# Two banks for the tokens-times-keys product, a bank of its own for the key sum, and a new order of the work around them

### What does this kernel compute?

```python
# attention, after a layernorm over channels
Q = feature_map(to_heads(conv1x1(x, wq, bq)))      # elu + 1
K = feature_map(to_heads(conv1x1(x, wk, bk)))
V = to_heads(conv1x1(x, wv, bv)) / L
KV = jnp.einsum('bhld,bhlv->bhdv', K, V)
Z = 1.0 / (jnp.einsum('bhld,bhd->bhl', Q, K.sum(axis=-2)) + EPS)
out = jnp.einsum('bhld,bhdv,bhl->bhlv', Q, KV, Z) * L
x = x + conv1x1(out, wo, bo)
# experts, after a layernorm over channels of each token
gate_logits = jax.nn.softmax(x @ W_gate + b_gate, axis=-1)
thresholds = jax.nn.sigmoid(x @ W_thr + b_thr) * MAX_THRESHOLD
weights = (gate_logits - thresholds) * (gate_logits >= thresholds)   # then divided by their sum
results = jnp.einsum('etf,te->tf', ex_out, weights)  # ex_out = x @ W_exp + b_exp
```

### What was edited?

The sum of tokens times keys goes into two banks (6 and 5), one per half of the channels, instead of two halves of bank 6. ScalarE copies each half when that half is complete. The key sum goes to bank 4, and TensorE no longer waits for the copy before it; `form_mix`, which writes bank 4, waits for VectorE's reading of the key sum. Both means of the projection weights use bank 4 in turn. The value product goes by channel halves in its outer loop. On TensorE, pair 1's queries are projected in one call, and pair 2's in two, one on each side of `form_mix`. On GpSimd low pieces 3 and 5 are added (they were VectorE's), and all four of its pieces come earlier. ScalarE forms the means of the output weights ahead of the copies, and the output weights are loaded ahead of the third group of experts. The order on ScalarE and VectorE changes in several places.

```diff
-DVE_PIECES = (0, 1, 2, 3, 4, 5)
+DVE_PIECES = (0, 1, 2, 4)
...
-        turn_banks = banks[4:6]
+        p_wmean = banks[4]
         p_o, p_tq = banks[4], banks[5]
-        p_xk, p_kv = banks[6], banks[7]
+        xk_banks = (banks[6], banks[5])
+        p_kv = banks[7]
...
-        p_ksum = banks[6][:, C:2 * C]
+        p_ksum = banks[4][:, 0:C]
...
+            sp.dma_start(wo_raw[:, :, :], wo).then_inc(ld_wo, 16)
             load_experts(2)
-            sp.dma_start(wo_raw[:, :, :], wo).then_inc(ld_wo, 16)
             load_experts(3)
...
             fold_keys()
+            experts_low(3)
             dot_queries(1)
+            experts_low(5)
+            experts_low(6)
+            experts_low(7)
             scale_tokens(0)
             scale_queries(1)
-            gp.wait_ge(qz_dve, 1)
-            experts_low(6)
-            experts_low(7)
             scale_tokens(1)
...
             def products_out():
-                act.wait_ge(keys_added, PAIRS)
-                act.activation(xk[:, :], p_xk[:, :], ACT.Copy).then_inc(xk_set, 1)
+                for c in range(K2):
+                    act.wait_ge(keys_added, c + 1)
+                    act.activation(xk[:, c * C:(c + 1) * C], xk_banks[c][:, 0:C], ACT.Copy).then_inc(xk_set, 1)
...
+            keys_exp(3)
             queries_exp(0)
-            keys_exp(3)
             experts_high(0)
             experts_high(1)
             experts_high(2)
+            queries_exp(1)
             experts_high(3)
             experts_high(4)
-            queries_exp(1)
+            output_weight_means()
             products_out()
             key_sums_out()
             output_weights()
             experts_high(5)
+            mix_out()
             experts_high(6)
-            mix_out()
             queries_out(0)
             mix_high()
+            experts_high(7)
             token_power(0)
             tokens_high(0)
             queries_exp(2)
             token_power(1)
             gate_exp(0)
-            experts_high(7)
...
+            queries_map(0)
+            queries_in(1)
             experts_low(0)
-            queries_in(1)
-            queries_map(0)
+            experts_low(1)
             queries_map(1)
-            experts_low(1)
             experts_low(2)
-            experts_low(3)
+            experts_low(4)
             input_means()
             dot_queries(0)
+            mask_kv()
             denominator_sums(0)
-            mask_kv()
             invert_denominators(0)
             scale_queries(0)
-            experts_low(4)
             denominator_sums(1)
             queries_in(2)
+            invert_denominators(1)
             mix_low()
             residual(0)
-            experts_low(5)
-            invert_denominators(1)
             tokens_low(0)
+            residual(1)
             queries_in(3)
-            residual(1)
             gate_logits(0)
...
                     for c in range(K2):
-                        last = pe.matmul(p_xk[:, c * C:(c + 1) * C], n1[:, t, half(c)], k_o[:, t],
-                                         start=t == 0 and c == 0, stop=t == TILES - 1, skip_group_check=True)
-                last.then_inc(keys_added, 1)
+                        last = pe.matmul(xk_banks[c][:, 0:C], n1[:, t, half(c)], k_o[:, t], start=t == 0, stop=t == TILES - 1)
+                        if t == TILES - 1:
+                            last.then_inc(keys_added, 1)
...
             def sum_keys():
                 pe.wait_ge(k_fold_set, 1)
                 pe.wait_ge(ones_set, 2)
-                pe.wait_ge(xk_set, 1)
                 pe.matmul(p_ksum, ones[:, :], k_fold[:, :], start=True, stop=True).then_inc(ksum_done, 1)
...
             def form_kv():
-                pe.wait_ge(xk_set, 1)
                 pe.wait_ge(ld_wv, 16)
-                for v in range(K2):
-                    for c in range(K2):
+                for c in range(K2):
+                    pe.wait_ge(xk_set, c + 1)
+                    for v in range(K2):
...
             def form_mix():
+                pe.wait_ge(q_dot_dve, 1)
                 pe.wait_ge(kv_set, 1)
...
-            project_queries(1, 1)
-            project_queries(1, 1, 1)
+            project_queries(1)
...
-            project_queries(2)
+            project_queries(2, 1)
             form_mix()
+            project_queries(2, 1, 1)
             turn_queries(0)
             project_queries(3, 1)
```

More of the change, by code:

```diff
@@ L438, in other_biases, with output_weight_means @@
                 act.activation(b_og[:, :], p_bog[:, 0:C + E + 1], ACT.Copy).then_inc(bias_set, 1)
-            def output_weights():
+            def output_weight_means():
                 act.wait_ge(ld_wo, 16)
@@ L445, in output_weights @@
                                    accum_out=wo_c[:, k, C:C + 1]).then_inc(wo_mean, 1)
+            def output_weights():
                 for k in range(K2):
@@ L614, in weights_in @@
                 for k in range(K2):
-                    dve.tensor_tensor(kq_w[n][:, k], turn_banks[n][:, 0:C], wkq_t[:, n, k], ALU.add).then_inc(w_set_in, 1)
+                    dve.tensor_tensor(kq_w[n][:, k], p_wmean[:, 0:C], wkq_t[:, n, k], ALU.add).then_inc(w_set_in, 1)
             def biases_low():
@@ L912, in weight_means @@
                 pe.wait_ge(w_pair_set, n + 1)
-                pe.matmul(turn_banks[n][:, 0:C], cen_n[:, :], w_pair[:, n], start=True, stop=True).then_inc(w_mean_done, 1)
+                pe.matmul(p_wmean[:, 0:C], cen_n[:, :], w_pair[:, n], start=True, stop=True).then_inc(w_mean_done, 1)
             def project(t, n, to, signal):
```

### What did one profiled run look like?

How to read it: one execution, slowest core, us unless ns; L and a number is a source line. 1 busy time by engine, 2 the same in 40 slices (tenths; PEclk the granted TensorE clock), 3 DMA queues, 4 the chain that set the end, 5 groups by cost and what they waited for, 6 DMA issues and landing times.

```text
span 92.8 us, 1694 instructions; the slowest of 8 cores (92.0 to 92.8 us)
## 1 busy us (share of the span) xinstructions
PE 87.6 (94%) x470; PEld 74.8 (81%) x470; DVE 70.5 (76%) x231; ACT 44.1 (47%) x130; POOL 57.1 (62%) x117
## 2 busy tenths in 40 slices
PE   5899999999979999999999999999999999999960
PEld 5657888888668888889888889789889789788850
DVE  1026799769769889989799789795887786889870
ACT  3121549969368745760663281454183254372200
POOL 6402878969323009893479999789929638649600
PEclk9999999999999999999999999999999999999999
DMA  1999998981000000000000100101000101001011
GB/s 23 277 224 297 292 265 237 322 315 55 0 7 4 4 0 0 0 4 0 0 0 7 56 0 0 56 4 60 4 0 1 56 0 52 4 0 56 7 56 60
DMA packets 4093, 6.51 MB, mean 70 GB/s; under 512 B 402, under 2 KB 1523, under 8 KB 4084
## 3 DMA queue, kind: packets, MB, share of 16 engines
q1 hardware_dynamic: 4080, 6.40, 22.5%
q10 hardware_dynamic: 4, 0.00, 0.1%
HBM read 5.36 MB, written 1.05 MB: 69 GB/s over the span
## 4 chain that ended last, share of the span: by engine, by line
PE 92%; DMA 3%; issue 1%; ACT 1%; DVE 1%; DVEq 0%
PE bank L892 70%; PE bank L941 7%; DMA b_pad<-in_b_rows 3%; PE bank L909 3%; PE bank L1013 2%; PE bank L986 2%; PE bank L913 1%; PE bank L1080 1%; PE bank L924 1%; PE bank L956 1%; PE bank L971 1%; PE bank L1068 1%; PE bank L949 1%; PE bank L963 1%; ACT xk L487 1%
## 5 line engine op out<-in xcount | busy, mean ns | idle before, releaser
L892 PE MATMUL bank<-we_hi,n_hi 128*128 128x512 f32 (+2 forms) x82 | 22.7, 358 | 0.0
L892 PE MATMUL bank<-we_hi,n_lo 128*128 128x512 f32 (+2 forms) x82 | 21.7, 346 | 0.0
L892 PE MATMUL bank<-we_lo,n_hi 128*128 128x512 f32 (+2 forms) x82 | 21.7, 345 | 0.0
L892 PEld LDWEIGHTS bank<-we_lo,n_hi 128*128 128x128 f32 x82 | 14.2, 188 | 2.0
L892 PEld LDWEIGHTS bank<-we_hi,n_lo 128*128 128x128 f32 x82 | 14.1, 188 | 2.1
L771 DVE SCALAR_TENSOR_TENSOR acc<-bank,w_scale,acc 128x256 f32<-128x256 f32 x28 | 13.5, 481 | 0.9 <-PE bank L892 0.3
L892 PEld LDWEIGHTS bank<-we_hi,n_hi 128*128 128x128 f32 x82 | 13.2, 190 | 1.1
L508 ACT ACTIVATE square<-x 128x256 f32<-128x256 f32 x8 | 3.3, 418 | 13.7 <-DVE x L708 13.7
L377 POOL TENSOR_TENSOR triple<-bias_sum,x_in 128x256 f32<-128x256 f32 x7 | 5.2, 737 | 5.2 <-ACT x_in L546 5.1
L892 PE MATMUL bank<-q_w,x_in 128*128 128x256 f32 x32 | 7.7, 382 | 0.0
L513 ACT ACTIVATE n_hi<-bank 128x256 fp32r<-128x256 f32 x8 | 3.1, 385 | 9.2 <-PE bank L1013 9.2
(11 more groups left out here) (130 smaller groups left out, 193.2 us busy)
## 6 DMA issues: line engine op xcount, KB each, us to landing
we_raw<-in_w_gated SPq DMA_DIRECT2D x3, 512.0 KB, 11.7
x_in<-in_x_cm SPq DMA_DIRECT2D x4, 256.0 KB, 6.2
x_tok<-in_x_tm SPq DMA_DIRECT2D x4, 256.0 KB, 6.8
out_x<-y SPq DMA_DIRECT2D x8, 128.0 KB, 1.7
we_raw<-in_w_gated SPq DMA_DIRECT2D x1, 522.0 KB, 10.1
wkq_t<-in_wk SPq DMA_DIRECT2D x1, 256.0 KB, 4.2
wkq_t<-in_wq SPq DMA_DIRECT2D x1, 256.0 KB, 6.8
wv_t<-in_wv SPq DMA_DIRECT2D x1, 256.0 KB, 8.2
```

Of the source, the lines that this page charges most:

```text
L892: m = pe.matmul(to, a, b, start=first and n == 0, stop=last and n == len(terms) - 1)
```

### How long did it take before?

| | us |
|---|---|
| time, median of 3 runs (lowest to highest) | 94.54 (94.21 to 95.06) |
| the profiled execution's own time | 94.71 |
| its span, slowest core (all cores) | 92.8 (92.0 to 92.8) |
| busy on it: TensorE matmul | 87.6 (94%) |
| VectorE | 70.5 (76%) |
| GpSimd | 57.1 (62%) |
| ScalarE | 44.1 (47%) |
| DMA: mean over the span | 70 GB/s, most of it in the first 23 us |

### Faster or slower?

The kernel now needs 0.58% less time.

The change makes the kernel a little faster: 94.44 us before and 94.00 us after (medians of 13 executions each), ratio 0.9942 with a 95% interval of 0.992 to 0.9963. That is 0.55 us (0.35 to 0.76), half of what was forecast, and inside the forecast range.

What follows compares the result with a forecast made beforehand. The prediction took the kernel as bound by TensorE (PE 92% of the span). The hole closing by 1.0 to 1.15 us, less 0.1 for a later first gate, was to give 93.4 us, range 92.9 to 94.1.

Steps and rivals of the forecast that it cites:

- The hole closes by 1.0 to 1.15 us: Between key products' end and queries' projection, 2.95 us holding 1.77 of work: some 1.15 us waiting, nearly all to go.
- ScalarE has the means of the output weights done in its idle time, and the copies come in time: Ahead of the copies: about 0.8 us of means fit in 1.53 us idle; first half ready about when key sum ends.
- the other outcome that the prediction named: ScalarE begins the halves only near 26.2 and the gate's delay stalls the first token: 95.3 us; slower given 0.05.
- Mask, mix and turning move up in step: Behind the closed hole: these steps were to come earlier along with it; no separate size given.
- The low pieces on GpSimd are ready before their products: Low pieces put on GpSimd were to be done before the products that need them; no size given.
- TensorE is saturated behind, so the gain reaches the end: Behind the changed place PE has no slack, so the gain should reach the kernel's end, less 0.1.
- The 0.1 that had been set aside for a later first gate on VectorE: At the first gate on VectorE: its later start was to take 0.1 us off the gain.

Runs made afterwards that it cites:

- the banks alone: The kernel before with only the change's banks, copies and their waits, all orders and low pieces as before; 104.60 against 105.68 us, ratio 0.9902.

### Why was the prediction right or wrong?

The main cause of the measured outcome: the change closes the hole behind the tokens-times-keys products (the time in which TensorE waited for ScalarE's copies) as forecast, and by bringing the key sum forward it makes GpSimd's dot product of queries and key sum (that of pair 1) start while VectorE still has the token means to do, a small operation of 8 columns. VectorE is stopped until GpSimd is done (1.24 us for an operation that took 0.22), its own dot product (that of pair 0) and the mask come late, and TensorE waits 0.53 us ahead of the mix, the product with the output weights. With nothing else changed than that the means were moved behind the scaling of pair 0's queries, that wait is gone, and the median span of the cores at full clock falls from 91.65 to 91.2 us. On cores with a granted clock of 0.81, where the two operations don't meet, the unmoved change gains 1.38 us, or 1.3% (104.20 against 105.58 us).

Point by point:

- The hole closes by 1.0 to 1.15 us: right. From the start of the projection of pair 3's keys to the end of the value bias, behind which pair 2's queries follow, it took 13.34 us before (28.38 less 15.04) and 12.32 after (26.63 less 14.31), 1.02 less.
- ScalarE has the means of the output weights done in its idle time, and the copies come in time: right. It was idle for 0.46 us ahead of the copies; the other outcome that the prediction named, copies begun too late and 95.3 us, did not come.
- "Mask, mix and turning move up in step": this is the step that failed. The mask moved up less than TensorE did, as VectorE was held by GpSimd. The price was 0.53 us of waiting, and the four instructions of the mix behind it took 1.11 us in the chain of waits where they had taken 0.87 in the kernel before. Of 1.02 us only 0.23 were left at the turned queries.
- The low pieces on GpSimd are ready before their products: right; no product waited for one. That they could slow VectorE was not asked: VectorE's own low pieces, 0.68 to 0.70 us each before, took up to 1.43 beside GpSimd's work.
- TensorE is saturated behind, so the gain reaches the end: right. What was won at the turned queries came through: behind them the kernel took 0.37 us less in the median of 8 cores, which the 0.36 of the next point account for. The 0.1 that had been set aside for a later first gate on VectorE did not show.
- Not foreseen at all: the end of the kernel is 0.36 us shorter, ahead of VectorE's last operation (0.40 to 0.04 us of issue). It came with the two low pieces taken from VectorE: with both put back the 0.40 us were there again on all 8 cores. Without it the time would have been near 94.4 us, so it is luck that the time fell inside the forecast range of 92.9 to 94.1.

The sum itself was not kept to: 1.0 to 1.15 us less 0.1, taken from 94.54, give 93.5 to 93.6 us and not 93.4. The 1.1 us that 93.4 stands for were too large by about 0.87 us at their place (1.1 less 0.23), and 0.36 us came elsewhere; together 0.59, where 0.55 (0.35 to 0.76) were measured.

The hold between the engines could have been suspected: the Trainium skill ("SBUF — State Buffer", "Who interferes with whom") says that VectorE and GpSimd share one pair of SBUF ports, that a VectorE operation in a two-port mode, which a `tensor_scalar` can enter, contends with GpSimd for it, and that whichever issues first keeps the pair for its whole instruction while the other stands still. The Trainium skill says there as well that a VectorE operation with at most one input in SBUF, outside the two-port modes, is free of it. The traces agree in both parts: four small `tensor_scalar` operations that ran beside one of GpSimd's ended 0.03 us behind it, and VectorE's dot product that reads one side from PSUM took 0.67 us beside GpSimd's. In which mode an operation ran, no trace here shows.

What stays open: what fills the 0.40 us ahead of the last operation. Only its link with the two pieces was shown. The Trainium skill ("Runtime: NRT & Kernel Launch", "Instruction fetch mechanics") says that instructions are fetched in blocks and that crossing into a new block is mostly hidden; no run here shows whether that is the cause. In none of the 24 traced cores with the 0.40 us does a packet of the instruction queues move during them. Nor was the kernel tried with both small VectorE operations clear of GpSimd's. How the 0.30 us that the whole change loses against the banks alone at full clock divide between the new order and the low pieces on GpSimd stays open too: the kernel with the pieces back on VectorE was traced only at the lower clock, where the token means are not held.

### What carries over to other kernels?

When a change makes one result come earlier, look at every engine that is waiting for it, not only at the one on the critical path: the release also starts work on the others, at a moment at which it had not run before. Between VectorE and GpSimd the length of an operation in an old trace holds only for the neighbours it had there; a small operation ahead of the critical one can cost nearly the whole length of a GpSimd operation, so put such small work where GpSimd is idle, and let the critical one read PSUM. A run of one part of a change alone is worth its price: here, at full clock, the banks alone gained nearly as much as the whole change.

### What did the runs show of the hardware that was not expected?

- Operations of 8 and 16 columns on VectorE, with one tensor input, took 1.24, 1.26, 1.01 and 0.71 us beside a GpSimd operation, and 0.22 and 0.17 without. Each ended 0.03 us behind GpSimd's.
- The same program on the same chip, in the same execution, had cores with a granted clock of 1.00 and cores with 0.81 from 14 us on. They differ in more than speed: a collision of two engines that needs them to meet within a few tenths of a microsecond was there on the one kind and absent on the other, so the change was worth 0.6% where all cores had 1.00, and 1.3% where most had 0.81.
- Ahead of VectorE's last operation there are 0.40 us on all 24 profiled cores of the three programs with 231 VectorE instructions, and 0.04 us on all 64 profiled cores of the programs with 229, at either clock.
